# A decoder kernel whose first group starts between the loads, with wider transposes of its negated maxima

### Which function is being tuned?

```python
def reference(x, ctx_1024, itok_BxS_0_7, itok_BxS_0_4092, mask, ...):
    x = x + _L0_attn_ref(_layernorm(x), ...)     # rmsnorm, conv, state-space block, gate, then an MLP of width 512
    x = x + _L0_xattn_ref(_layernorm(x), ctx, advisor_ids, pointer_ids, ...)   # three gathered rows, two softmaxes
    x = x + _L0_ffn_ref(_layernorm(x), ...)      # ternary weights: mean of |W| over the tensor, then round
    x = x + _L1_attn_ref(_layernorm(x), ...)     # causal attention, 16 heads of 8, conv over tokens, attention again
    x = x + _L1_xattn_ref(_layernorm(x), ctx, mask, ...)   # cross attention, 16 heads of 8
    x = x + _L1_ffn_ref(_layernorm(x), ...)      # 8 experts of width 256, the best 2 of each token
    return x
```

### What was edited?

The loads that the first half of chain_a needs go to a list of their own (FIRST), split over the queues of SyncE and ScalarE; the others are issued by SyncE alone behind them, the expert weights among them. The remaining preparation is cut into five parts on VectorE and three on TensorE, which are run between labelled places of chain_a(0). Its PSUM results move from PA to PC and PB, and some rooms that hold raw weights are others. The ORDER strings of fill, loop and drain are the same. Apart from that, the negated maxima lie in rows of 128 columns, zero but for 16 of them, and are transposed as 128 by 128.

```diff
@@ rooms of weights that are only needed while preparing
-        mw1 = part("seg", 0, [E, F])
+        mw1 = part("cturn", 0, [E, F])
-        pick32 = part("mix", 0, [4 * P])
-        causT32 = part("mix", 512, [4 * S])
+        pick32 = part("keys", 0, [4 * P])
+        causT32 = part("keys", 512, [4 * S])
@@ the negated maxima
-        shs = sb("shs", [P, 2, 2, 2, 8], bf16)
+        shs = sb("shs", [P, 2, 2, P], bf16)
+            pool.memset(shs[:, :, :, :], 0.0)
@@ VectorE, top()
-                    hi = shs[:, t % 2, :, 0, :].rearrange("p c (m h) -> p c m h", h=2)
-                    lo = shs[:, t % 2, :, 1, :].rearrange("p c (m h) -> p c m h", h=2)
+                    hi = shs[:, t % 2, :, S:S + 8].rearrange("p c (m h) -> p c m h", h=2)
+                    lo = shs[:, t % 2, :, S + 8:S + 16].rearrange("p c (m h) -> p c m h", h=2)
@@ TensorE, attend()
-                            ins = tr(PB[S:SHR, 0, S * cc:S * cc + S].bitcast(bf16),
-                                     shs[:, t % 2, cc, :, :].rearrange("p s m -> p (s m)"), identb[:, :])
+                            ins = tr(PB[:, 0, S * cc:S * cc + S].bitcast(bf16), shs[:, t % 2, cc, :], identb[:, :])
@@ the lists: what the first half of chain_a needs goes to FIRST, the rest to LOADS
-        load(after[:, :], W("c_after"))
+        load(after[:, :], W("c_after"), FIRST)
...
-        load(causal[:, :], W("c_causal"), FIRST)
+        load(causal[:, :], W("c_causal"))
...
-        load(mw1[:, :, :], W("L1_ffn_W1").rearrange("e k f -> k e f"), FIRST)
-        load(mw2[:, :, :], W("L1_ffn_W2").rearrange("e (c k) d -> k (e c) d", c=2), FIRST)
+        load(mw1[:, :, :], W("L1_ffn_W1").rearrange("e k f -> k e f"))
+        load(mw2[:, :, :], W("L1_ffn_W2").rearrange("e (c k) d -> k (e c) d", c=2))
@@ SyncE
+            sp.dma_start(xin[:, :, :], x_v[0]).then_inc(sig("x_loaded"), 16)
+            sp.wait_ge(sig("preset"), 2)
             for dst, src in FIRST[::2]:
                 sp.dma_start(dst, src, ...).then_inc(sig("first_loaded"), 16)
-            for dst, src in LOADS[::2]:
-                sp.dma_start(dst, src, ...).then_inc(sig("weights_loaded"), 16)
-            sp.wait_ge(sig("preset"), 10)
-            for dst, src in PADDED:
-                sp.dma_start(dst, src, ...).then_inc(sig("weights_loaded"), 16)
...
+            for dst, src in LOADS:
+                sp.dma_start(dst, src, ...).then_inc(sig("weights_loaded"), 16)
             loads(0)
@@ VectorE: its preparation in two
             link(v.tensor_scalar(w_in[:, :], w_in[:, :], norm1[:, :], None, ALU.mult))
...
+            v.wait_ge(sig("act_setup"), 1)
+            v.tensor_scalar(negA[:, :], negA[:, :], -1.0, None, ALU.mult).then_inc(sig("setup_done"), 3)
+            v.wait_ge(sig("setup_done"), 3)
+
+            def setup():
+
+                v.wait_ge(sig("weights_loaded"), 16 * NLOADS)
+                v.wait_ge(sig("preset"), 14)
@@ part 1: |f1|, |f2|, pick, shift, cvp, owp, ewv_par, council, vb_par (L658 to L682)
...
+                yield
@@ part 2: mb1, mw2, mw1, mw1h, mw1l (L643 to L647)
...
+                yield
+                v.wait_ge(sig("pe_setup"), 1)
@@ part 3: fscale, f1q, f2q, council (L684 to L696)
...
+                yield
+                v.wait_ge(sig("pe_setup"), 2)
@@ part 4: woutT, wqk, wqkT, owT, cvT, wvT, f1T, f2T (L702 to L711), read from PC and PB instead of PA
...
+                yield
+                v.wait_ge(sig("pe_setup"), 3)
@@ part 5: wvo (L715)
...
+                v.memset(mark[:, :], 0.0).then_inc(sig("setup_done"), 3)
+                v.wait_ge(sig("setup_done"), 6)
...
-            alone(chain_a(0))
+            head, rest = chain_a(0), setup()
+            for label in ("A08", "A10", "A12", "A17", "A19"):
+                until(head, label)
+                next(rest, None)
+            alone(head)
@@ TensorE: its preparation, now in PC and PB
+            head, rest = chain_a(0), setup()
+            for label in ("A08", "A14", "A18"):
+                until(head, label)
+                next(rest, None)
+            alone(head)
@@ ScalarE
+            act.wait_ge(sig("preset"), 2)
             for dst, src in FIRST[1::2]:
                 act.dma_start(dst, src, ...).then_inc(sig("first_loaded"), 16)
-            for dst, src in LOADS[1::2]:
-                act.dma_start(dst, src, ...).then_inc(sig("weights_loaded"), 16)
-            act.wait_ge(sig("weights_loaded"), 16 * (NLOADS + len(PADDED)))
+            act.wait_ge(sig("first_loaded"), 16 * len(FIRST))
             act.activation(negA[:, :], alog[:, :], ACT.Exp).then_inc(sig("act_setup"), 1)
...
-            alone(chain_a(0))
+            head = chain_a(0)
+            until(head, "A11")
+            act.wait_ge(sig("dve_setup"), 2)
+            act.activation(council[:, :], council[:, :], ACT.Exp).then_inc(sig("act_setup"), 1)
+            until(head, "A18")
+            act.wait_ge(sig("setup_done"), 6)
+            alone(head)
@@ GpSimd
-            alone(chain_a(0))
+            head = chain_a(0)
+            until(head, "A23")
+            pool.wait_ge(sig("setup_done"), 6)
+            alone(head)
@@ new helper
+        def until(chain, label):
+
+            for at in chain:
+                if at == label:
+                    break
```

More of the change, by code:

```diff
@@ L389, in program @@
         load(ident[:, :], W("c_ident"), FIRST)
-        load(after[:, :], W("c_after"))
-        load(uptot[:, :], W("c_upto"))
-        load(seen[:, :], W("c_seen"))
-        load(causal[:, :], W("c_causal"), FIRST)
+        load(after[:, :], W("c_after"), FIRST)
+        load(uptot[:, :], W("c_upto"), FIRST)
+        load(seen[:, :], W("c_seen"), FIRST)
+        load(causal[:, :], W("c_causal"))
         load(iota[:, :], W("c_iota"))
-        load(coef[:, :], W("c_coef"))
+        load(coef[:, :], W("c_coef"), FIRST)
         load(pick32[0:SHR, :], W("c_pick"))
@@ L399, in program @@
         load(norm1[:, :], W("L0_attn_norm1_w").rearrange("(k o) -> k o", o=1), FIRST)
[L400 to L407, removed]
+        load(cw_x[:, :, :], W("L0_attn_conv_w")[0:DI, :].rearrange("(c k) w -> k c w", c=2), FIRST)
+        load(cb_x[:, :], W("L0_attn_conv_b")[0:DI].rearrange("(c k) -> k c", c=2), FIRST)
+        load(cw_bc[0:NS, :], W("L0_attn_conv_w")[DI:DI + NS, :], FIRST)
+        load(cw_bc[32:32 + NS, :], W("L0_attn_conv_w")[DI + NS:DI + 2 * NS, :], FIRST)
+        load(cb_bc[0:NS, :], W("L0_attn_conv_b")[DI:DI + NS].rearrange("(k o) -> k o", o=1), FIRST)
+        load(cb_bc[32:32 + NS, :], W("L0_attn_conv_b")[DI + NS:DI + 2 * NS].rearrange("(k o) -> k o", o=1), FIRST)
+        load(dtb[:, :], row(W("L0_attn_dt_bias")), FIRST)
+        load(alog[:, :], row(W("L0_attn_A_log")), FIRST)
         for hh in range(NH):
-            load(dskip[S * (hh % 2):S * (hh % 2) + S, hh // 2:hh // 2 + 1], row(W("L0_attn_D")[hh:hh + 1], S), PADDED)
+            load(dskip[S * (hh % 2):S * (hh % 2) + S, hh // 2:hh // 2 + 1], row(W("L0_attn_D")[hh:hh + 1], S), FIRST)
         load(ngate[:, :], W("L0_attn_norm_gate_w").rearrange("(c k) -> k c", c=2), FIRST)
@@ L413, in program @@
         load(w1m[:, :], W("L0_attn_mlp_w1"), FIRST)
-        load(b1m[:, :], W("L0_attn_mlp_b1").rearrange("(c k) -> k c", c=4))
-        load(w2m[:, :, :], W("L0_attn_mlp_w2").rearrange("(c k) d -> k c d", c=4))
-        load(b2m[:, :], row(W("L0_attn_mlp_b2")))
+        load(b1m[:, :], W("L0_attn_mlp_b1").rearrange("(c k) -> k c", c=4), FIRST)
+        load(w2m[:, :, :], W("L0_attn_mlp_w2").rearrange("(c k) d -> k c d", c=4), FIRST)
+        load(b2m[:, :], row(W("L0_attn_mlp_b2")), FIRST)
         for n_, k in enumerate(("Wqj", "Wkj", "Wvj", "Wqi", "Wki", "Wvi", "Wout")):
@@ L440, in program @@
                     at = ((j * 2 + cc) * 2 + h2) * HD
[L441 removed]
+                    load(ewo[at:at + HD, :], wo_v[j, cc, h2])
         load(gate[:, :], W("L1_ffn_gate_W"))
[L443 to L445 removed]
+        load(mw1[:, :, :], W("L1_ffn_W1").rearrange("e k f -> k e f"))
+        load(mb1[:, :], W("L1_ffn_b1").rearrange("e (c k) -> k (e c)", c=2))
+        load(mw2[:, :, :], W("L1_ffn_W2").rearrange("e (c k) d -> k (e c) d", c=2))
         load(mb2[:, :], W("L1_ffn_b2"))
@@ L624, in _ @@
             v.wait_ge(sig("first_loaded"), 16 * len(FIRST))
-            v.wait_ge(sig("preset"), 14)
+            v.wait_ge(sig("preset"), 5)
             c = [0]
@@ L672, in _ @@
[L672 to L692, removed]
@@ L708, in _ @@
-            link(v.tensor_copy(wvT[:, :], PA[:, 2, 256:384]))
-            par(lambda h2: wv_par[:, h2, :], lambda h2: wvT[:, :])
-            v.tensor_copy(f1T[:, :], PB[:, 0, 0:256].bitcast(bf16))
-            v.tensor_copy(f2T[:, :, :].rearrange("p a b -> p (a b)"), PB[:, 1, 0:256].bitcast(bf16))
-            v.tensor_copy(dw[:, :], dz[:, :]).then_inc(sig("dve_setup"), 1)
-            v.wait_ge(sig("pe_setup"), 3)
-            for x_ in range(2):
```

(118 more changed lines are left out.)

45 lines of the change are left out of this document (3 added, 42 removed).

### Where does the old version spend its time?

How to read it: one execution, slowest core, us unless ns; L and a number is a source line. 1 busy time by engine, 2 the same in 40 slices (tenths; PEclk the granted TensorE clock), 3 DMA queues, 4 the chain that set the end, 5 groups by cost and what they waited for, 6 DMA issues and landing times.

```text
span 2646.6 us, 76547 instructions
## 1 busy us (share of the span) xinstructions
PE 2209.2 (83%) x30410; PEld 1637.9 (62%) x30410; DVE 1917.4 (72%) x6077; ACT 1141.3 (43%) x2019; POOL 412.9 (16%) x706
## 2 busy tenths in 40 slices
PE   2557788988988888988988898898888898898867
PEld 1335566766666666666666676666666666666655
DVE  4464778787777878787777878777787878777444
ACT  0242544545354443544454454535444354444221
POOL 2121202112111111112120211211111111210000
PEclk9777789898989988898998989898998889898677
DMA  4000000000000000000000000000000000000000
GB/s 107 7 5 7 1 14 6 10 10 2 14 7 14 6 14 6 8 8 6 14 6 14 6 10 10 2 14 7 14 6 14 6 8 8 6 4 6 4 5 5
DMA packets 64090, 27.95 MB, mean 11 GB/s; under 512 B 32600, under 2 KB 62624, under 8 KB 63728
## 3 DMA queue, kind: packets, MB, share of 16 engines
q1 hardware_dynamic: 57120, 20.88, 3.1%
q10 hardware_dynamic: 6608, 1.92, 0.3%
HBM read 18.60 MB, written 4.19 MB: 9 GB/s over the span
## 4 chain that ended last, share of the span: by engine, by line
issue 62%; PE 15%; POOL 10%; DVE 8%; ACT 3%; SPq 1%; POOLq 0%; DMA 0%; DVEq 0%; ACTq 0%
POOL prod L574 2%; POOL rs L527 2%; PE PB L1652 2%; PE PC L1876 2%; POOL room_seg L560 1%; DVE bh L1079 1%; POOL dp L548 1%; POOL dp L552 1%; PE PB L1743 1%; PE PA L1482 1%; DVE h L759 1%; POOL ctxTB L600 1%; POOL acc L612 1%; POOL xb L582 1%; SPq L455 1%
## 5 line engine op out<-in xcount | busy, mean ns | idle before, releaser
L1876 PE MATMUL PC<-mw,room_hidden 128*128 128x128 f32 x2048 | 260.9, 281 | 1.4 <-DVE acc L1205 1.3
L1876 PEld LDWEIGHTS PC<-mw,room_hidden 128*128 128x128 f32 x2048 | 241.4, 193 | 11.7 <-issue 6.0
L1031 DVE TENSOR_REDUCE nmx<-PB 128x16 f32<-128x1024 f32 x128 | 156.5, 1223 | 72.1 <-PE PB L1688 71.6
L1357 ACT ACTIVATE room_turn<-PB 128x512 f32<-128x512 f32 x256 | 138.9, 595 | 118.3 <-PE PB L1711 117.5
L1743 PEld LDWEIGHTS PB<-Vx,room_turn 128*64 128x64 f32 x4096 | 145.4, 151 | 69.1 <-ACT room_turn L1357 42.9
L1205 DVE SCALAR_TENSOR_TENSOR acc<-PC,cwt,acc 128x128 f32<-128x128 f32 x512 | 143.8, 344 | 50.1 <-PE PC L1876 49.4
L1743 PE MATMUL PB<-Vx,room_turn 128*64 128x18 f32 x4096 | 158.2, 222 | 23.2 <-ACT room_turn L1357 23.2
L527 POOL TENSOR_TENSOR rs<-var,mhalf 128x8 f32<-128x8 f32 (+1 forms) x64 | 75.5, 1179 | 577.3 <-DVE var L867 347.2
L1414 ACT ACTIVATE room_hidden<-PC,mb 128x512 f32<-128x512 f32 x128 | 87.7, 685 | 113.0 <-PE PC L1850 112.3
L1353 ACT ACTIVATE shift<-PB 16x256 bf16<-16x256 bf16 x128 | 47.9, 374 | 201.9 <-PE PB L1694 201.4
L1701 PE MATMUL PB<-shift,pick 80*128 80x256 bf16 x512 | 81.4, 283 | 51.8 <-ACT shift L1353 51.8
(11 more groups left out here) (363 smaller groups left out, 5323.7 us busy)
## 6 DMA issues: line engine op xcount, KB each, us to landing
xin<-in_x_dram SPq DMA_DIRECT2D x16, 256.0 KB, 3.2
ctxn<-in_ctx_dram SPq DMA_DIRECT2D x16, 256.0 KB, 2.8
out_dram<-acc SPq DMA_DIRECT2D x16, 256.0 KB, 3.8
idsb<-in_itok_BxS_dram SPq DMA_DIRECT2D x32, 64.0 KB, 2.7
maskE<-in_mask_Bx1xSxS_ff_dram SPq DMA_DIRECT2D x16, 128.0 KB, 3.3
room_seg<-in_L_ffn_W_dram SPq DMA_DIRECT2D x1, 1024.0 KB, 8.1
w_in<-in_L_attn_W_in_dram SPq DMA_DIRECT2D x1, 274.0 KB, 2.8
w1m<-in_L_attn_mlp_w_dram ACTq DMA_DIRECT2D x1, 256.0 KB, 5.3
```

The costliest lines, as they stand in the source:

```text
L1031: v.tensor_reduce(nmx[:, t % 2, :], PB[:, :, :].rearrange("p k (a s) -> p (k a) s", s=S), AX.X, ALU.max, negate=True).then_inc(sig("shift_ ...
L1357: act.activation(PT[:, t % 2, q, :, :].rearrange("p a s -> p (a s)"), PB[:, q, :], ACT.Exp).then_inc(sig("PT_ready"), 1)
L1876: ins = mm(PC[:, 2, tile(t)], hid[:, e % 2, c_, tile(t)], mw2[:, 2 * e + c_, :], start=(c_ == 0), stop=(c_ == 1))
```

### What were the times without the change?

| | us |
|---|---|
| median of 3 runs | 2661.7 |
| lowest and highest | 2641.2, 2665.53 |
| the profiled execution, its own time | 2648.69 |
| its span in the trace | 2646.6 |

### What did the forecast say?

Behind the head it took the kernel as a fixed interleaving of three groups, bound by waits between engines. Its terms, 2661.7 - 18 + 1, gave about 2644 us; it predicted 2643 us, range 2615 to 2666.

### Did it help?

New time over old: 0.9929, so faster.

Over 20 runs of each kernel the changed one takes 2627.65 us (2614.43 to 2646.39) and the one before 2645.99 us (2632.44 to 2665.53), a ratio of 0.9929 with a 95% interval of 0.9906 to 0.9952: 18.3 us less. The profiled execution took 2616.56 us, its span is 2614.4 us, 32.2 us less than the span of before.

What follows compares the result with a forecast made beforehand.

Steps and rivals of the forecast that it cites:

- the head: First 51.53 us, before VectorE touches the first group: starting that group earlier would save a net 18 us.
- two terms it put near nothing: Wide transposes in the attention steps, put at 1 us cost, and the interleaving behind the head, where nothing would shorten it.
- The work on the first group would start near 16 us: VectorE's chain on the first group, waiting only for the short list of loads, would start 35.5 us earlier.
- Of 21 us of preparation some 15.5 would stay on the path: VectorE's preparation, now inside the first group's chain: waits, one of 3.90 us ahead of the gate, hide the rest.
- the last weight would come 2 us late: Long list issued by one queue: last weight 0 to 4 us late at the chain's first pause, put at 2 us.
- The wide transposes of the negated maxima: Two transposes per attention step: 256 loads growing by 30 to 60 ns cost 0 to 8 us, put at 1 us.
- Nothing would shorten the loop: Behind the head, a fixed interleaving of three groups bound by waits between engines; nothing seen that shortens it.
- The strongest way to the other side: Wider loads and a lower TensorE clock lengthen each of 128 attention steps by 0.25 us: 32 us, ending near 2676 us.

### Why was the prediction right: the head paid 18.8 us, and two terms it put near nothing had opposite signs?

The main cause of the measured 18.3 us is the early start of the first group. VectorE began its statistics 36.1 us earlier, 17.3 us of that went to the preparation now run between its stages, and the first group closed at 141.56 us instead of 160.32. That what counts is the overlap, and not the shorter first list, is shown: with the same lists but the whole preparation ahead of the first group, it closed at 174.96 us and the kernel took 1.015 of before.

The prediction went through these steps.

- The work on the first group would start near 16 us instead of 51.53. It started at 15.39.
- Of 21 us of preparation some 15.5 would stay on the path, and the last weight would come 2 us late. Together 17.3 us were given back where 17.5 was forecast: 2.1 waiting for the weight and 6.1 for the first part, 4.0 for the expert weights, 0.7 ahead of the gate, where 64 small products of TensorE ran at a granted clock of 0.50 instead of 1.00 (2.04 us against 1.21), 0.1 for the third part, 3.1 for the transposed weights, 0.6 for the last part, and the rest in small steps on the way to the close. With the part on the expert weights moved into an 11 us wait, the close came 3.8 us earlier, so the cost of that part was its place and not its work.
- The wide transposes of the negated maxima (128 columns instead of 16) would cost 1 us, since 256 weight loads would grow by 30 to 60 ns. This step missed, on both sides. A load grew by 10 ns only (98 against 88), yet in the kernel before, the wide form alone made 2682.04 us of 2652.39, by the medians; over all runs it took 1.0099 (1.007 to 1.0127) of before. Behind an early head its price isn't settled: on one chip the changed kernel took 0.9914 (0.9879 to 0.9949) of before and the narrow form (the same early head, 16 columns kept) 0.9889 (0.9846 to 0.9931), while the 0.9929 of the result and the 0.9853 (0.983 to 0.9876) of the narrow form on another chip lie further apart.
- Nothing would shorten the loop, and so the gain of the head would come out one for one. This missed as well. A pass of the loop takes some 150.2 us at a mean granted TensorE clock of 0.91 or 0.92, and 153 to 158 where the clock falls to 1.2 GHz further times; a slow pass of 153.4 us in the kernel before had two such falls that the fast pass beside it lacked. How many passes are slow depends, among other things, on when the loop begins: with the narrow transposes and an early head the kernel took 2614.22 us on one chip (against 2652.39 before) and 2620.82 on another (against 2646.84); delayed by 46 idle multiplications of VectorE, so that the first group closed where it did before, it took 2652.73 on that second chip, 1.0016 (0.9992 to 1.0039) of before and 32 us more, for 18 us at the close of the first group. With the wide form the same delay cost 55 us.
- The prediction's sum, 2661.7 - 18 + 1, is 2644.7 us and not 2644, and the 2643 it ends on is 18.7 us under the 2661.7 it started from. That this agrees with the 18.3 measured is in part luck: two terms that it put near nothing had opposite signs. The early moment took slow passes away from the loop, and the wide form adds them where the head is late; that the two offset each other in the changed kernel is inferred from these runs, and no run shows their sum apart. Both kernels' medians lie 13 us above their fastest run (2627.65 over 2614.43, 2645.99 over 2632.44), and the two fastest runs differ by 18.0 us, near the head's 18.8. That the forecast stood at 2643 us and the measured median at 2627.65 is the base: it started from 2661.7 us, three runs of a kernel whose 20 runs have their median at 2645.99.
- The strongest way to the other side was 32 us from 0.25 us in each of 128 attention steps, by wider loads and a lower clock. A loss of about that size was real where the head was late, 26 to 30 us, but as extra falls of the clock in some passes, not as a price per step; in two profiled executions of the changed kernel all 13 passes took 150.1 or 150.2 us.

What stays open is why the wide form meets more of these falls than the narrow one, why some runs of the same program meet them and others don't (the changed kernel has runs at 2614.8 and at 2646.4 us on one chip), and whether it is the lateness of the loop or its beginning at certain moments that counts, since one delay only was tried. No run here takes that apart.

The runs told apart two reasons for the narrow form gaining more than its head, 38 us with the first group closed 19 us earlier (the moment of the loop's begin, or something in the structure of the head), and the pure delay leaves the moment. That it acts through the clock is read from rows: within one kernel the slow passes have the lower mean clock, 0.90 against 0.92 before, and the same matmuls, in the same order and with the same waits ahead of them, took 0.63 us in a slow pass and 0.38 in a fast one.

### What carries over to other kernels?

Cut a long preparation into parts and put each into a wait of the first group that is at least as long; a part of 4.1 us in a wait of 3.9 cost 0.1, one of 6.6 on a stretch whose waits came to 2.4 cost 4.0. Don't read a change of the loop from one pair of executions where the clock falls in some passes: split the time into head, passes and tail, and compare passes of the same clock. An edit of the head can move the loop by about as much again as the head itself gains (19 us more on one chip, 14 on another) or, with the wide transposes, by more (37), and a pure delay shows how much of that is only the moment.

### What did the runs show of the hardware that was not expected?

The same code with the same waits met falls of TensorE's granted clock in one pass and not in the next, and a pure delay of 21 us ahead of the first group brought 4 slow passes of 13, in a regular turn, where the form without it had none in one profile and its first three in another. The fastest form, the early head with the narrow transposes, was steady on one chip, where four of its five runs lie between 2613.96 and 2614.43 us, and ranged from 2614.02 to 2628.0 us on another. The Trainium skill, on its page "TensorE: Matmul & The Clock Gate", Part 1, says that the gate follows recent activity in windows that run free of the start of the kernel. The turn of fast and slow passes fits such a rule, and so does the spread of runs of one program; four runs within 0.5 us show that the same course can also repeat. Less of the granted clock does not always cost time: the fastest run of the changed kernel (2614.43 us) had a mean granted clock of 0.872, and the narrow form needs the same time (2614.43 us) at 0.880.

A weight load of 128 bf16 columns took 98 ns and one of 16 columns 88 ns, so padding a small transpose to full width was almost free per load, though not for the kernel with the late head. And with the long list issued by one queue behind the short one, VectorE had its last weight at 38.8 us, where two queues had brought it at 32.1 us; the early chain waited 2.1 us for it.
